# Eight batches through attention, LoRA, WKV and experts: the chain of each batch respaced, its experts begun in slot 46 instead of 40

**Trace summary.** How to read it: one execution, slowest core, us unless ns; L and a number is a source line. 1 busy time by engine, 2 the same in 40 slices (tenths; PEclk the granted TensorE clock), 3 DMA queues, 4 the chain that set the end, 5 groups by cost and what they waited for, 6 DMA issues and landing times.

```text
span 1107.0 us, 13701 instructions
## 1 busy us (share of the span) xinstructions
PE 966.4 (87%) x4085; PEld 353.2 (32%) x4085; DVE 619.9 (56%) x2063; ACT 585.2 (53%) x1132; POOL 471.1 (43%) x864
## 2 busy tenths in 40 slices
PE   2077678676999999999999999999999999998997
PEld 1011113122333343333333332334333433443443
DVE  2166577676658565766576666756675654315100
ACT  4035465555556656566566556756555566433332
POOL 3023353444455445455445445634543455322210
PEclk9998889878999999999999999999999999989999
DMA  3236021003110320013101310131001000110110
GB/s 76 77 91 155 19 64 34 10 12 85 50 29 21 79 66 30 11 51 96 36 11 44 83 58 11 39 81 53 14 9 39 21 20 20 47 31 9 39 48 10
DMA packets 43769, 49.21 MB, mean 44 GB/s; under 512 B 7981, under 2 KB 32870, under 8 KB 42150
## 3 DMA queue, kind: packets, MB, share of 16 engines
q1 hardware_dynamic: 40604, 47.73, 16.1%
q10 hardware_dynamic: 3090, 0.60, 0.3%
HBM read 39.25 MB, written 8.52 MB: 43 GB/s over the span
## 4 chain that ended last, share of the span: by engine, by line
PE 66%; DVE 12%; DMA 5%; issue 4%; SPq 4%; ACT 3%; POOL 3%; ACTq 1%; POOLq 0%; DVEq 0%
PE ps L722 62%; DVE biased L1001 4%; DMA x_row<-shares 2%; PE ps L733 2%; SPq L430 2%; DMA k_stack<-qk_parts_dram 2%; PE ps L824 1%; DVE mixed L1076 1%; POOL x_share L555 1%; DMA shares<-share_t 1%; SPq L410 1%; ACTq L582 1%; DVE den L1084 1%; SPq L438 1%; DVE x_res L968 1%
## 5 line engine op out<-in xcount | busy, mean ns | idle before, releaser
L1001 DVE CUSTOM_DVE_ANT_0 biased<-ps,band 128x512 bf16<-128x512 f32 x512 | 330.9, 684 | 233.3 <-PE ps L722 231.9
L544 POOL TENSOR_TENSOR probs<-probs,near 128x128 f32<-128x128 f32 x512 | 242.7, 482 | 337.8 <-ACT probs L635 331.7
L635 ACT ACTIVATE probs<-ps 128x512 f32<-128x512 f32 x512 | 278.9, 598 | 67.2 <-PE ps L722 66.2
L722 PE MATMUL ps<-hidden,w 128*128 128x512 f32 x512 | 283.7, 636 | 0.0
L692 ACT ACTIVATE hidden<-ps 128x512 f32<-128x512 f32 x256 | 152.4, 596 | 244.4 <-PE ps L722 244.1
L722 PE MATMUL ps<-x_share,w 128*128 128x512 f32 x512 | 265.2, 600 | 1.9 <-POOL x_share L555 1.9
L722 PE MATMUL ps<-k_stack,q_stack 60*128 60x512 bf16 x512 | 172.2, 410 | 51.8 <-DMA k_stack<-qk_parts_dram 28.6
L722 PE MATMUL ps<-q_stack,k_stack 62*128 62x512 bf16 x512 | 164.4, 400 | 13.9 <-DMA q_stack<-max_parts 11.2
L722 PE MATMUL ps<-probs,v_aug 128*9 128x512 f32 x1024 | 142.8, 632 | 8.1 <-POOL probs L544 8.0
L722 PEld LDWEIGHTS ps<-hidden,w 128*128 128x128 f32 x512 | 81.8, 189 | 150.6 <-issue 102.0
L555 POOL TENSOR_TENSOR x_share<-x_row,h_t_d 128x512 f32<-128x512 f32 x64 | 81.6, 1276 | 106.2 <-DMA x_row<-shares 58.3
(11 more groups left out here) (210 smaller groups left out, 909.4 us busy)
## 6 DMA issues: line engine op xcount, KB each, us to landing
x_row<-shares SPq DMA_DIRECT2D x64, 256.0 KB, 3.9
qk_parts_dram<-qk_parts SPq DMA_DIRECT2D x96, 64.0 KB
q_stack<-qk_parts_dram SPq DMA_DIRECT2D x48, 128.0 KB
k_stack<-qk_parts_dram SPq DMA_DIRECT2D x48, 128.0 KB
w<-in_w SPq DMA_DIRECT2D x16, 256.0 KB, 5.5
x_in<-in_x SPq DMA_DIRECT2D x8, 256.0 KB, 4.1
q_stack<-max_parts SPq DMA_DIRECT2D x128, 2.0 KB
x_skip<-in_x SPq DMA_DIRECT2D x8, 256.0 KB, 3.0
```

The costliest lines, as they stand in the source:

```text
L544: pool.tensor_tensor(block_, block_, near[:, head(g, r), :], ALU.mult).then_inc(S["near_done"], 1)
L635: act.activation(probs[:, step % 2, r, :], ps[:, BANK_EXP[v % 2], :], ACT.Exp, scale=SLOPES[head(step // NT, r)]).then_inc(S["exp_done"], 1)
L722: return pe.matmul(out, lhs, rhs, start=start, stop=stop, skip_group_check=True, **kw)
L1001: dve.tensor_tensor_reduce(biased[:, u % 2, :], ps[:, BANK_MAX[u % 2], :], band[:, (NT - 1 - i) * P:(NT - 1 - i) * P + SEQ], 1.0, LOWEST, ...
```

**Timings so far.**

| what | value |
|---|---|
| time, median of 3 runs (lowest, highest) | 1103.2 us (1102.88, 1104.1) |
| the profiled execution: its own time, its span | 1108.82 us, 1107.0 us |
| TensorE busy (matmuls) | 966.4 us, 87% of the span |
| VectorE busy | 619.9 us, 56% |
| ScalarE busy | 585.2 us, 53% |
| GpSimd busy | 471.1 us, 43% |
| mean granted TensorE clock | 0.968 |

**Computes.**

```python
x = x + LN(attention(LN(x)))      # 16 heads of 8, ALiBi bias, softmax over 512
x = x + LN(lora_experts(LN(x)))   # base product, 8 routed rank-8 pieces
x = x + LN(wkv(LN(x)))            # inner LN, token mixing, scan, sigmoid gate
x = x + LN(moe(LN(x)))            # 8 experts 128 -> 512 -> 128, top 2, mean
```

**Modification.** The steps of CHAIN get new places, most of them 0.5 to 1 slot apart (from 23.9 to 43.9 instead of 23.9 to 38.4). The experts begin in slot 46 of their batch instead of 40, and the steps behind them move with them. The residual gets three buffers instead of two, the outputs of three products ("ao", "bo", "co") share one buffer, and two waits of ScalarE are on the addition just before.

```diff
-MOE_AT = 40
+MOE_AT = 46
 CHAIN = [
-    (23.9, "heads_all"), (24.4, "attn_mm"), (24.9, "res_a"), (25.4, "stats_b"), (25.9, "norm_b"),
-    (26.4, "lora_t"), (26.9, "route"), (27.4, "outer"), (27.9, "outer_t"), (28.6, "lora_mm"), (28.9, "stats_bo"),
-    (29.4, "res_b"), (29.9, "stats_c"), (30.9, "norm_c"), (31.6, "wkv_t"), (31.65, "delta"),
-    (31.9, "mix_k"), (32.1, "wkv_k"), (32.4, "mix_v"), (32.6, "wkv_v"), (32.9, "mix_r"), (33.1, "wkv_r"),
-    (33.15, "wkv_num"), (33.6, "wkv_gate"), (34.1, "wkv_mul"), (34.4, "wkv_out"), (34.9, "stats_co"),
-    (35.4, "res_c"), (35.9, "stats_d"), (36.4, "norm_d"), (36.9, "moe_t"), (37.4, "gate"),
-    (37.9, "share"), (38.4, "share_t"),
-    (56.36, "expert_sum"), (57.1, "yt"), (57.4, "stats_do"), (57.9, "res_d")]
+    (23.9, "heads_all"), (24.9, "attn_mm"), (25.5, "res_a"), (26.0, "stats_b"), (26.6, "norm_b"), (27.4, "lora_t"),
+    (28.4, "route"), (28.9, "outer"), (29.9, "outer_t"), (30.9, "lora_mm"), (31.3, "stats_bo"), (31.9, "res_b"),
+    (32.4, "stats_c"), (33.4, "norm_c"), (33.9, "wkv_t"), (33.95, "delta"), (34.6, "mix_k"), (34.9, "wkv_k"),
+    (35.2, "mix_v"), (35.9, "wkv_v"), (36.3, "mix_r"), (36.6, "wkv_num"), (36.9, "wkv_r"), (37.5, "wkv_gate"),
+    (38.3, "wkv_mul"), (38.9, "wkv_out"), (39.4, "stats_co"), (40.0, "res_c"), (40.5, "stats_d"), (41.2, "norm_d"),
+    (41.9, "moe_t"), (42.9, "gate"), (43.4, "share"), (43.9, "share_t"),
+    (MOE_AT + 16.36, "expert_sum"), (MOE_AT + 17.1, "yt"), (MOE_AT + 17.4, "stats_do"), (MOE_AT + 17.9, "res_d")]
...
         for e in range(EXPERTS):
-            add(base + MOE_AT + 2 * e - 1.3, "x_share", b, e)
+            add(base + MOE_AT + 2 * e - (1.3 if e > 0 else 0.8), "x_share", b, e)
...
-        x_res = [sb(f"x_res{k}", [P, NT, D]) for k in range(2)]
+        x_res = [sb(f"x_res{k}", [P, NT, D]) for k in range(3)]
...
-        normed = {n: sb(f"normed_{n}", [P, NT, D]) for n in LN}
+        normed = {n: sb(f"normed_{n}", [P, NT, D]) for n in ("a", "b", "c", "d", "do", "ao")}
+        normed["bo"] = normed["co"] = normed["ao"]
...
             def lora_copied(b):
-                if b > 0:
-                    act.wait_ge(S["res_b"], at(b, 0, 1))
+                act.wait_ge(S["res_a"], at(b, 1, 1))
                 from_misc("lora_mm", b, normed["bo"][:], src=tiles(misc))
...
             def wkv_copied(b):
-                if b > 0:
-                    act.wait_ge(S["res_c"], at(b, 0, 1))
+                act.wait_ge(S["res_b"], at(b, 1, 1))
                 from_misc("wkv_out", b, normed["co"][:], src=tiles(misc))
```

More of the change, by code:

```diff
@@ L708, in _ @@
                 "norm_b": lambda b: normalize(b, "b", x_attn, rstd["b"]),
-                "norm_c": lambda b: normalize(b, "c", x_res[b % 2], rstd12),
-                "norm_d": lambda b: normalize(b, "d", x_res[b % 2], rstd["d"]),
+                "norm_c": lambda b: normalize(b, "c", x_res[b % 3], rstd12),
+                "norm_d": lambda b: normalize(b, "d", x_res[b % 3], rstd["d"]),
                 "heads_all": lambda b: from_misc("heads_all", b, heads_all_t[:]),
@@ L1136, in _ @@
                 "route": route_logits, "outer": route_outer, "stats_bo": lambda b: stats_from_misc(b, "bo", "lora_mm"),
-                "res_b": lambda b: add_residual(b, "bo", x_attn, x_res[b % 2], "res_b"),
-                "stats_c": lambda b: stats_of_sum(b, "c", x_res[b % 2], "res_b"),
+                "res_b": lambda b: add_residual(b, "bo", x_attn, x_res[b % 3], "res_b"),
+                "stats_c": lambda b: stats_of_sum(b, "c", x_res[b % 3], "res_b"),
                 "mix_k": lambda b: mix(b, 0, mix_k), "mix_v": lambda b: mix(b, 1, mix_v), "mix_r": lambda b: mix(b, 2, mix_r),
@@ L1141, in _ @@
                 "stats_co": lambda b: stats_from_misc(b, "co", "wkv_out"),
-                "res_c": lambda b: add_residual(b, "co", x_res[b % 2], x_res[b % 2], "res_c"),
-                "stats_d": lambda b: stats_of_sum(b, "d", x_res[b % 2], "res_c"), "gate": gate_top, "share": gate_share,
+                "res_c": lambda b: add_residual(b, "co", x_res[b % 3], x_res[b % 3], "res_c"),
+                "stats_d": lambda b: stats_of_sum(b, "d", x_res[b % 3], "res_c"), "gate": gate_top, "share": gate_share,
                 "stats_do": lambda b: stats_from_misc(b, "do", "yt"),
-                "res_d": lambda b: add_residual(b, "do", x_res[b % 2], normed["do"], "res_d")})
+                "res_d": lambda b: add_residual(b, "do", x_res[b % 3], normed["do"], "res_d")})
 _OUT = (BATCH, SEQ, D)
```

**Effect.** Run time went up by 3.1%.

| | before | after |
|---|---|---|
| time, median of 4 runs each | 1103.04 us | 1139.74 us |
| ratio of after to before (95% interval) | | 1.0307 (1.0281 to 1.0334) |
| the profiled execution: its own time, its span | 1108.82 us, 1107.0 us | 1139.94 us, 1138.1 us |
| TensorE busy | 966.4 us | 977.3 us |
| mean granted TensorE clock | 0.968 | 0.946 |

The change made the kernel about 34 us slower (by the ratio); 1098 us had been forecast, 1112 us at most. The profiled execution of the kernel before is 5.8 us above its median, that of the kernel after is at its median.

What follows compares the result with a forecast made beforehand. TensorE was taken to bound the kernel wherever experts run beside the attention, but not in the slots before the first experts. The terms +9 - 10 - 8 + 6 - 2 gave -5 us, so 1098 us, range 1086 to 1112.

Steps and rivals of the forecast that it cites:

- Six more slots without experts cost +9 us: Before each batch's experts, stretch 200:280: about 1.45 us TensorE idle a slot, so six more slots cost about +9 us.
- Steps a whole slot apart save 10 us behind the attention: Last batch's chain, 960:1040: producers get about twice the time, giving -7 us of TensorE idle and -3 us of clock.
- The thinner chain of batch 0 saves 2 us: Chain of batch 0: with its steps spread thinner it should save about 2 us.
- The waits of the steady part fall by 8 us: Steady part: half-slot waits for exp_k 4.7, normed_b 3.0 and mixed 2.8 us should mostly go, -8 us.
- the doubled uses of the misc bank bring 6 back: wkv_t, wkv_k beside ht_a, k_mm three batches later: about 0.8 us each, +8 us, perhaps half; +6 in the sum.
- The way to a slower kernel that the forecast named: Slots and misc uses cost full 9 and 8 us, waits behind attention stay, 8 us return: 1112 us; slower 0.30.

**Why the prediction was wrong.**

The forecast was 1098 us, 5 us less than before; measured were 1139.74 us, 34 us more by the ratio 1.0307. The outcome is the sum of three parts, each the difference of two measured kernels:

| part | shown by | us |
|---|---|---|
| experts begun six slots later, with the four steps ahead of them and the new buffers | the kernel after with the old places of all other chain steps: 1.0298 | +33 |
| chain respaced, without the collision | the same against the kernel after with stats_a half a slot earlier: 1.0298 to 1.0069 | -25 |
| stats_c and stats_a side by side | that kernel against the kernel after: 1.0069 to 1.0307 | +26 |

The first two parts do not stand alone. In the kernel of the first row the four moved steps meet old places (share_t the outer_t of the next batch, gate its route), and TensorE waits 4.4 us for these two in slots 48 to 112. The second row takes that away again, so both contain a cost that is in neither change by itself; how much of it no run shows.

**Main cause, a term that the forecast did not have: the collision, +26 us.** The new place of stats_c (32.4), the layer-norm statistics of one batch, lies directly ahead of stats_a of the batch three later (32.5). So GpSimd does 13 small dependent operations in a row, 5.6 us, ScalarE stands still at normed_a (30.0 us in all against 4.3 us before), and TensorE waits for ScalarE's hidden blocks, 15.4 us in four. Moving stats_a alone by half a slot took the kernel from 1.0307 to 1.0069 of the kernel before, and the wait at normed_a to 0.5 us; making the same neighbourhood in the kernel before cost 1.0214. Where most of the meetings are, half of the cost is clock: in slots 48 to 112 that move took 9.0 us off TensorE's idle time and 9.0 us off its busy time, the mean granted clock going from 0.98 to 1.00. With ScalarE coming later to normed_a and GpSimd's order kept, the kernel took 1.0184: the wait at normed_a was gone (0.3 us), but TensorE then waited 9.4 us in four for GpSimd's products, and the clock stayed at 0.98.

The forecast did search the places for neighbours, but only those that share the misc bank, the one PSUM bank of most small products (wkv_t and ht_a, wkv_k and k_mm). It put nothing for what stands side by side on the engines' own lists. That step took the time out of the forecast's range: without the collision it would be 1.0069 of 1103 us, about 1111 us, where 1112 us was the upper bound. That is still 0.7% above the kernel before, not 0.5% below it, so the sum failed in a second step.

**"Six more slots without experts cost +9 us."** Right in kind, too small, and this is the term of the sum that was mis-sized. It took the 80 us of 200:280 for 16 slots of 5 us with 1.45 us of idle time each. VectorE's first-pass operations show 12 slots in 191.9 to 275.5, 7.0 us each. That is as long as a slot with experts takes (eight in the 56.30 us below). So expert work taken out of a slot gives back little time there, while all of it comes back behind the attention. A batch's expert products kept TensorE busy for 69.6 us in 16 slots (448.0:564.3 of the kernel before), about 26 us for six slots (an estimate). The eight slots 40 to 48 show the exchange. Kernel before, eight slots with experts, then kernel after, the first six without:

```profile
275.50:331.80 56.30, 55.39 (x257) 20.90 (x257) 34.37 (x123) 33.00 (x66) 27.99 (x54) 1.00 0.13 40
```

```profile
271.00:322.10 51.10, 43.97 (x221) 16.29 (x222) 33.53 (x134) 27.23 (x55) 22.08 (x46) 0.83 0.14 42
```

Six slots of expert work less shorten the stretch by 5.2 us only: TensorE idles 7.1 us instead of 0.9 us, and runs at a mean clock of 0.83. With the old chain the eight slots took 57.5 us, no less than with the experts. There the work lengthened the end, behind slot 127, by 23.0 us, and the start up to slot 48 gained 5.0 us: 18 us net, not 9. The Trainium skill, "TensorE: Matmul & The Clock Gate", section "HAM oscillation — how this bites in real kernels", describes TensorE throttled again at each recurring wait; the 0.83 here against 1.00 with the experts in the gaps agrees.

**"Steps a whole slot apart save 10 us behind the attention."** Right in kind: with the experts at 46, the stretch behind slot 127 took 229.1 us with the old chain and 215.6 us with the new one, 13.5 us less, 8.5 us of it idle time. The kernel before had shorter waits there than the one with the old chain (2.9 against 5.2 us for mixed), so against it the saving may be smaller; no run shows it.

**"The thinner chain of batch 0 saves 2 us."** The start did get shorter, but that the respacing did it is not shown. Slot 40 began at 275.5 us before, at 271.0 us after and at 263.4 us with stats_a half a slot earlier, but also at 269.3 us with the old chain and the experts at 46. The kernel before has one wait of its own there: GpSimd waited 5.97 us for the DMA with the first shares of the experts, and TensorE behind it 4.2 us. Moving the experts took that wait of TensorE away with either chain.

**"The waits of the steady part fall by 8 us, the doubled uses of the misc bank bring 6 back."** The mechanism of the second half was right and well sized: in slots 48 to 112 TensorE waited 3.8 us for xs_t and 2.7 us for exp_k, four times each, 6.5 us. The first half misread one wait: in the kernel before the product behind exp_k (max_t, at 32.19) stood 0.09 slots behind wkv_k (32.1) in the same misc bank, so the 4.7 us for exp_k came from a doubled use of the bank and not from a half-slot distance. The search also missed one doubled use, lora_t and head_t, both at 27.4: the wait for h_t_b, 0.8 us each time. So the net of -2 us did not come: even without the collision slots 48 to 112 took 476.8 us against 465.2 us. TensorE's waits there in the kernel with stats_a earlier (314.9:791.7):

```profile
PE ps L721 <- DVE maxima L1000: 6.1, 10, 1.5
PE ps L732 <- ACT xs_t L570: 3.8, 4, 1.0
PE ps L721 <- POOL probs L545: 3.5, 4, 1.0
PE ps L823 <- ACT h_t_b L570: 3.1, 4, 0.8
PE ps L721 <- ACT exp_k L570: 2.7, 4, 0.7
```

They make 19.2 us; the kernel before had 10.7 us of named waits in those slots. Waits on some neighbours in the list were traded for waits on others. Moving the experts with the old chain also cost 8.7 us in these slots; its trace names 4.4 us of waits for share_t and gates, 2.3 us for heads and 5.4 us for mixed (2.3 us before), but no run took one of them away. The new chain with the experts at 40 was not tried either, where share_t (43.9) would come after the experts it feeds.

**The way to a slower kernel that the forecast named** ended at 1112 us, with 9 us for the slots, 8 us for the doubled uses and 8 us regained. It had the right kind of cost, extra slots and new neighbours, but neither the true size of the slots nor the collision. That the kernel without the collision ends near it is luck: the slots cost more than it had, and the respacing gave more back.

**What to carry to other kernels.**

When steps of a software-pipelined plan are moved, compare each new place, modulo the batch length, with the places of all other batches' steps on every engine's own list, not only on the shared buffer: a short dependent series on an engine that is 42% busy here cost 26 us of 1140, because ScalarE's in-order list and GpSimd's own stood behind it, TensorE behind both, and TensorE's clock fell with the waits. And before costing a moved stage, count the slots of a stretch from a record that occurs a fixed number of times in each; slots without the bulk work can last as long as slots with it (7.0 us each here).

**What the runs showed of the hardware.**

- A power of 128x4 elements on GpSimd took 1.01 us where additions, subtractions and products of the same size took 0.20 us (timeline of the kernel after). Three powers are more than half of the 5.6 us of the 13 operations.
- One 4.00 us wait of TensorE costs more than itself. Kernel after, around the wait that ended at 455.8:

```profile
450.00:455.00 5.00, 1.81 (x7) 0.49 (x6) 1.62 (x6) 1.37 (x4) 4.53 (x11) 1.00 0.09 28
455.00:460.00 5.00, 4.19 (x15) 0.59 (x15) 1.31 (x4) 4.70 (x11) 2.22 (x6) 0.66 0.16 54
```

The granted clock was 0.66 on average in 455:460, a mix of the full and the half level (2.4 and 1.2 GHz). The first two expert products took 1.82 us together there, against 1.02 us before the wait:

```profile
449.06 1.02 PE L721 MATMUL ps<-x_share,w 128*128 128x512 f32 x2
...
455.81 1.82 PE L721 MATMUL ps<-x_share,w 128*128 128x512 f32 x2 [4.00 <-ACT hidden L691]
```

In slots 48 to 112 of the kernel after the clock was at the half level in four stretches, 17 us together, each beginning within a microsecond of the end of one of its four waits for a hidden block. With stats_a half a slot earlier, where the longest wait in these slots was 1.5 us, it stayed at the full level throughout.
